# A graph network on one core: the last register load of each group of counts takes eight values in place of seven

**Profiler page.** The page is one execution under the profiler, slowest core; times in us unless marked ns, Lnnn a source line. Parts: engine busy times, 40 slices in busy tenths (PEclk is TensorE's granted clock), DMA queues, the critical chain, the costliest instruction groups (busy, mean ns, idle before and its releaser), DMA issues. The chain is left out here.

```text
span 2731.8 us, 47870 instructions
## 1 busy us (share of the span) xinstructions
PE 1919.8 (70%) x11351; PEld 1045.9 (38%) x11352; DVE 1858.9 (68%) x4115; ACT 1459.0 (53%) x2545; POOL 1695.1 (62%) x1309
## 2 busy tenths in 40 slices
PE   5455566667999999999998636666667365666665
PEld 3233333334666666666666411111111121111122
DVE  4544444444777777777776578888985688888874
ACT  1133333334444445444444138778878278777784
POOL 7588700004777777777777327777778177777774
PEclk6555555557999989999999657887788678877777
DMA  2255544443333333333333512111222202222000
GB/s 57 80 210 206 204 172 169 169 169 113 93 93 93 93 93 94 93 93 94 93 93 93 228 53 84 53 43 74 84 84 85 84 0 84 84 84 84 0 0 12
DMA packets 95715, 265.82 MB, mean 97 GB/s; under 512 B 35822, under 2 KB 59790, under 8 KB 87166
## 3 DMA queue, kind: packets, MB, share of 16 engines
q1 hardware_dynamic: 67486, 206.99, 20.3%
q0 software_dynamic: 28128, 57.66, 8.2%
HBM read 176.68 MB, written 87.86 MB: 97 GB/s over the span
## 5 line engine op out<-in xcount | busy, mean ns | idle before, releaser
L487 POOL DMA_INDIRECT edge_mem<-table,edge_mem x832 | 869.1, 1045 | 584.2 <-DVEq L887 318.1
L528 POOL TENSOR_TENSOR node_mem<-node_mem 128x896 f32<-128x896 f32 x350 | 727.1, 2089 | 200.3 <-ACT node_mem L614 143.2
L623 ACT ACTIVATE ps<-node_mem 128x448 f32<-128x448 f32 x700 | 435.9, 623 | 166.9 <-POOL node_mem L528 93.1
L1028 DVE SCALAR_TENSOR_TENSOR node_mem<-ps,edge_mem 128x448 f32<-128x448 f32 x700 | 407.7, 616 | 166.2 <-ACT ps L623 102.4
L614 ACT ACTIVATE node_mem<-node_mem 128x448 f32<-128x448 f32 x700 | 457.9, 655 | 0.0
L1298 PE MATMUL ps<-node_mem 128*64 128x448 f32 x700 | 292.9, 712 | 174.1 <-DVE node_mem L1028 134.8
L1003 DVE SCALAR_TENSOR_TENSOR ps<-edge_mem,node_mem,ps 128x448 f32<-128x448 f32 x672 | 415.2, 679 | 0.0
L1298 PE MATMUL ps<-node_mem,x 128*64 128x448 f32 x700 | 284.3, 703 | 170.4 <-DVE node_mem L1028 132.0
L1181 PE MATMUL ps<-node_mem 128*128 128x100 bf16 x1612 | 248.1, 273 | 163.2 <-issue 156.9
L1208 PE MATMUL ps<-edge_mem,node_mem 128*128 x2496 | 318.1, 203 | 58.3 <-PEq L1201 31.2
L560 ACT COPY edge_mem<-ps 128x400 f32<-128x400 f32 x416 | 169.9, 530 | 338.1 <-PE ps L1181 338.1
(11 more groups left out here) (218 smaller groups left out, 2177.0 us busy)
## 6 DMA issues: line engine op xcount, KB each, us to landing
c_dram<-edge_mem SPq DMA_DIRECT2D x52, 1600.0 KB, 5.7
edge_mem<-c_dram SPq DMA_DIRECT2D x14, 5600.0 KB, 15.9
node_mem<-ds_dram SPq DMA_DIRECT2D x104, 256.0 KB
node_mem<-attrs SPq DMA_DIRECT2D x836, 12.0 KB
edge_mem<-table,edge_mem POOLq DMA_INDIRECT x832
table<-edge_mem SPq DMA_DIRECT2D x5, 320.0 KB, 3.9
x<-x SPq DMA_DIRECT2D x1, 768.0 KB
out<-edge_mem SPq DMA_DIRECT2D x1, 768.0 KB
```

The source lines that it names most:

```text
L487: g.indirect_dma_start(ring[:, i % RING, :], None, table, bass.IndirectOffsetOnAxis(src_e[:, i:i + 1], 0)).then_inc(g_sem[q % 4], 16)
L528: g.tensor_tensor(t_s[:, k % 3, :, :], t_s[:, k % 3, :, :], n_s[:, bb % 2, :, :], ALU.subtract).then_inc(sub_done, 1)
L623: a.activation(e_ps(k)[:, h, :], t_s[:, k % 3, h, :], ACT.Exp, bias=as02[:, h, hi:hi + 1], scale=0.8).then_inc(exp_done, 1)
L1028: v.scalar_tensor_tensor(by_win(p_s[:, k % 2, h, :]), by_win(e_ps(k)[:, h, :]), BIG, cblk[bb % NS3][:, :, hi, :], ALU.min, ALU.mult).then_ ...
```

**Starting point.**

| | before |
|---|---|
| median of 3 runs (lowest to highest) | 2732.19 us (2727.51 to 2733.28) |
| the profiled execution: its time, its span | 2733.62 us, 2731.8 us |
| TensorE, VectorE, ScalarE, GpSimd busy, share of the span | 70%, 68%, 53%, 62% |
| stage of counting | about 120 to 620 us of the span |
| there: TensorE's matmuls of L1181, busy and idle before, most of it ended by "issue" | 248.1 us busy, 163.2 us idle, 156.9 us of it "issue" |
| granted clock of TensorE from 120 to 400 us, from 400 to 620 us | 0.50, 0.50 of full speed |

**Task.**

```python
edge_index = jnp.stack([src, dst])
x = _layernorm(x + _L0_gnn_ref(x, edge_attr_8, edge_attr_16, edge_weight, ..., src, dst), axis=-1)
x = _layernorm(x + _L1_gnn_ref(x, edge_index, W1, as1, ad1, b1, W2, as2, ad2, b2), axis=-1)
```

**Patch.** GI is 31 and SLOTS is 32. At i = 24 of each group the load took `min(8, 31 - 24)`, seven values; it now takes eight. The eighth is the unused last slot of the group's row, and the register that gets it is not read.

```diff
                     if i % 8 == 0:
-                        at = load_regs(ET.PE, off_row, gr * SLOTS + i, min(8, GI - i), (SLOTS - 1) * PITCH)
+                        at = load_regs(ET.PE, off_row, gr * SLOTS + i, 8, (SLOTS - 1) * PITCH)
```

**Forecast.** The prediction took TensorE's own chain to bound the counting stage (52 groups, some 9.6 us each). Saving 2.65 us a group, 138 us in all, from 2732 us gave 2594 us, range 2565 to 2622 us.

**After the run.** New time over old: 0.9704, so faster.

The changed kernel takes 2650.36 us (median of 4 runs, 2648.75 to 2651.02) against 2731.39 us before: a ratio of 0.9704, with a 95% interval of 0.9687 to 0.9721. It is 81 us faster; 138 us were forecast, and the time lies above the range of 2565 to 2622 us.

A forecast was written before the change was run, and what follows sets the result against it.

The forecast's parts named there:

- The load of seven is the slow form and lies on the path: Chunk 24's register load on TensorE's chain: seven values take about 3.8 us, eight are quick; all of it lies on the path.
- The gap ahead of chunk 24, 3.09 us, shrinks to that ahead of chunk 8, 0.44 us: Between the matmuls of chunks 23 and 24: 2.65 us less a group, 138 us for 52 groups.
- The rival: Chunk 24's load is slow for its place, stays at 3.8 us; time remains 2732 us; chance given for within 0.2%: 0.08.
- Room for a shorter group: Counting: a period of 6.9 us still holds one-hots (4.02 us) and a 5.7 us store; 8.0 us stores take some back.
- A higher clock from a busier TensorE: Counting: a higher granted clock could add some gain, down to the store's pace; no size given.

**Why the prediction gave the right direction and too large a gain.**

The main cause of the gain: at the last register load of each group of 31 chunks, the sequencer of TensorE reads eight values in less time than seven. With no store in flight a load of seven took 1065 ns and one of eight 592 ns; the times of loads of one to eight values fit a reading in pieces, two of four values for eight, and one of four and three single ones for seven (the pieces themselves are in no record). That load stands on TensorE's chain, which is what bounds the counting, and it falls into the time in which the 1.6 MB store of the group before is in flight, so that each piece takes about 0.9 us and not about 0.3 us. The median load went from 3447 to 1791 ns, the sum over 52 groups from 181.2 to 94.3 us, and the kernel became 81 us faster (2731.39 to 2650.36 us).

- **The load of seven is the slow form and lies on the path: right, though its size was read too high.** The prediction put it at about 3.8 us, which is the longest of all; the median of the loads of seven is 3.45 us. The sum does not use this figure. TensorE's idle time put down to "issue" ahead of the counting matmuls fell from 156.9 to 65.8 us, and ScalarE waited 78.4 us less for TensorE. The span is 82.9 us shorter, nearly all of it in the counting. The some 4 us beyond that are within the few microseconds by which runs of one kernel differ, and were not followed up.
- **The gap ahead of chunk 24, 3.09 us, shrinks to that ahead of chunk 8, 0.44 us: wrong, and this is the step that failed.** The prediction said that nothing else differs at the two places but the number of values. Something did: the store is issued about a microsecond ahead of chunk 24's load, while those of chunks 8 and 16 come 6.8 us or more behind it. With the store held back in the kernel before, to fly at chunk 8 instead, the load of eight there rose from 590 to 1772 ns and the load of seven at chunk 24 fell from 3447 to 1063 ns. So the two causes multiply: clear of the store seven cost 1.8 times as much as eight (1065 and 592 ns), beside it 1.9 times (3447 and 1791 ns), and the store makes either about three times as long. The change takes away the first cause alone. The gap became 1.50 us, and 52 x (1.50 - 0.44) = 55 us of the 138 us stayed. The 2594 us of the forecast and these 55 us make 2649 us; 2650.36 us were measured. That this comes so near is in part luck: over all groups the gap was 168.6 / 52 = 3.24 us and not 3.09 us, and the sum leaves out the 7 us of new idle time below and the 4 us above.
- **The evidence was in the trace before.** Of the 52 loads of seven the first, ahead of any store, took 1071 ns, and the 51 others 3.1 to 3.9 us. The prediction rested on the median and the longest of 208 loads, which hide that.
- **The rival, that the load is long for its place and the time stays at 2732 us: wrong as it was put.** The width was worth 81 us. But the rival pointed at what the forecast missed: the load is long also for what flies beside it there, and 94.3 of the 181.2 us stayed.
- **Room for a shorter group: right, but not free.** TensorE waits 1.2 us in all for VectorE's one-hots. Landing times of the changed kernel's stores are not in its trace; with the last two loads made one of sixteen values ahead of the store, where the groups are shorter still, they land in 5.7 us in the median. A shorter group has another price: the loads of chunk 0 came nearer to the store, about 4.0 us behind its issue where it was 5.5 us, and rose from 591 to 1001 ns in the median. In 33 of 51 groups they now end behind ScalarE's first copy, by 5.9 us in sum, and the idle time ahead of a group's first matmuls grew by 7 us. With the load of sixteen the kernel took 2626.79 us, and this price grew by another 12 us.
- **A higher clock from a busier TensorE: did not come.** The granted clock of the counting is 0.50 before and after, though TensorE was busy for 205 us of a stretch of 280 us where it had been busy for 168 us.

**What to carry to other kernels.**

Try a register load that stands on the path of a sequencer at a whole number of fours, even if some of the values are not wanted: here eight cost less than seven, and four as little as one. Keep its start where a load of that size has been seen to be quick: starts at multiples of eight were, places 15 and 23 were not. Before a wait is priced by a like wait elsewhere, look at what the other queues do at either place, and at the first turn of the loop, where the neighbours are not yet in flight. A group of equal instructions with a maximum of six times its median can be two groups, and their places tell which is which.

**What the runs showed of the hardware.**

Away from the store a load of one to eight values from SBUF took 305, 547, 778, 335, 596, 837, 1065 and 592 ns (medians): four values in a row cost about as one. Eight values from places 15 and 23 of the row, no multiple of four, took 1.95 us where eight from place 8 took 0.59 us. Reading values in fours from a start at a multiple of four, and singly otherwise, fits all of these and the 1104 ns of sixteen values. The pieces themselves are in no record, and no start but multiples of eight and these two places was run, so this is an inference.

The Trainium skill, "DMA: Bandwidth & Descriptors", section "Latency and other measured facts", gives a floor of about 600 ns for a `tensor_load`. Here the load of eight takes about that, 592 ns, but a single value takes 303 to 321 ns and four 332 to 336 ns, so the measurement decides that these loads have no such floor.

A store of 1.6 MB that is read from SBUF at the same time makes a load about three times as long: one value 891 against 305 ns, four 929 against 335 ns, eight 1791 against 592 ns, seven 3447 against 1065 ns. The delay moves with the store, and it comes while the store's data move. In the changed kernel the store shown is issued at 449.37 us; its DMA traffic begins 0.8 us later and is over by about 4.9 us behind the issue (stretch, length, busy times of the engines, then granted clock, DMA share, GB/s):

```profile
449.37:450.20 0.83, 0.79 (x5) 0.44 (x5) 0.83 (x1) 0.00 (x0) 0.00 (x0) 0.50 0.00 0
450.20:454.25 4.05, 2.09 (x15) 1.20 (x14) 0.35 (x2) 0.69 (x2) 0.00 (x0) 0.50 0.97 405
454.25:455.40 1.15, 1.07 (x8) 0.67 (x9) 1.15 (x2) 1.15 (x4) 0.00 (x0) 0.50 0.05 14
```

Taken one by one in the kernel before, the changed one, the one with the store held back and the one with the load of sixteen, loads of eight that began 0.7 to 3 us behind a store's issue took 1.45 to 2.03 us, those that began 3 to 4.6 us behind it 0.85 to 1.66 us, and those that began 4.7 us or more behind it at most 0.61 us. Where the two meet on the way was not tried. Before the change the loads of seven took 3727 ns in the median up to 400 us, while GpSimd's gathers ran, and 3430 ns after; whether the gathers are the reason was not tried either.
